# Look-ups issued twice in some slots of two passes, and the last batch's output in two banks with its sums on VectorE

## The edit

In step 2 (batch 0) the look-ups of slots 1 to 4 issue their four matmuls twice, with the same operands and the same target. In step 33 (batch 31) the look-ups of all slots but 3 and 4 do so. The last batch's output (step 34) goes to two banks of the ring, one for each half of the nodes: the matmuls on x and on mean and std of both halves come ahead of the wait for the maxima, the two on the maxima behind it, and ScalarE copies each half on its own. The last batch's scaled sums and its final product move from GpSimd to VectorE.

```diff
             if "Z" in at and f == Z_SLOTS[0]:
-                order.append(("z", at["Z"]))
+                order += [("z", at["Z"])] + [("z", B)] * (at["Z"] == B - 1)
...
-            def look_up(b, c, f):
+            def look_up(b, c, f, times=1):
...
-                for r in range(2 * f, 2 * f + 2):
-                    for j in range(TILES):
-                        rows = slice(ROWS * j, ROWS * (j + 1))
-                        last = pe.matmul(ps_main[(c + f) % 2][:, j, r % 2, :], tableT[c % 2][rows, r, :],
-                                         hot[c % 2][rows, hot_place(r), :], start=True, stop=True)
+                for i in range(times * TILES * 2):
+                    r, j = 2 * f + i // TILES % 2, i % TILES
+                    rows = slice(ROWS * j, ROWS * (j + 1))
+                    last = pe.matmul(ps_main[(c + f) % 2][:, j, r % 2, :], tableT[c % 2][rows, r, :],
+                                     hot[c % 2][rows, hot_place(r), :], start=True, stop=True)
...
+            def z_last(b, c):
+
+                take_bank("z", B)
+                wait(pe, s_copied, copied("msT", b + 1))
+                out = [bank("z", b + t)[:, 0:J * D] for t in range(H)]
+                for t in range(H):
+                    pe.matmul(out[t], xT[c % 4][:, t, 0:P], w_x[:].rearrange("d j o -> d (j o)"), start=True, stop=False)
+                    pe.matmul(out[t], msT[c % 4][:, t, :], w_ms[:].rearrange("d j o -> d (j o)"), start=False, stop=False)
+                wait(pe, s_fold, 2 * (b + 1))
+                for t in range(H):
+                    pe.matmul(out[t], best[c % 2][:, t * P:(t + 1) * P], w_mx[:].rearrange("d j o -> d (j o)"),
+                              start=False, stop=True).then_inc(s_z_ps, 1)
...
-                        look_up(m, c - 2, f)
+                        look_up(m, c - 2, f, 2 if m == 0 and f in (1, 2, 3, 4) or m == B - 1 and f not in Z_SLOTS else 1)
...
-                    if "Z" in has and f in Z_SLOTS:
+                    if "Z" in has and f in Z_SLOTS and n < B - 1:
                         z_nodes(n, c - 3, Z_SLOTS.index(f))
+                    if "Z" in has and f == Z_SLOTS[1] and n == B - 1:
+                        z_last(n, c - 3)
...
+            def z_copy_last(b, c):
+                wait(act, s_y, 3 * (b - 1))
+                for t in range(H):
+                    wait(act, s_z_ps, b + t + 1)
+                    nc.scalar.activation(z[c % 2][:, t].rearrange("p j o -> p (j o)"), bank("z", b + t)[:, 0:J * D], ACT.Copy) \
+                        .then_inc(s_copied, 1)
...
+            def scaled_sum_last(b, c):
+                wait(dve, s_copied, copied("z", b + 2))
+                wait(dve, s_y, 3 * b)
+                scale = scaler[:, bass.ds(H * b, H), :].unsqueeze(3).to_broadcast([P, H, 2, D])
+                nc.vector.tensor_tensor(zs[:], z[c % 2][:, :, 1:3, :], scale, ALU.mult).then_inc(s_y, 1)
+                wait(dve, s_y, 3 * b + 1)
+                nc.vector.tensor_tensor(y1[:], z[c % 2][:, :, 0, :], zs[:, :, 0, :], ALU.add).then_inc(s_y, 1)
+                wait(dve, s_y, 3 * b + 2)
+                wait(dve, s_res, b - 1)
+                nc.vector.tensor_tensor(y[c % 2][:], y1[:], zs[:, :, 1, :], ALU.add).then_inc(s_y, 1)
+
+            def normalise_last(b, c):
+                wait(dve, s_rstd, b + 1)
+                wait(dve, s_out[c % 2], half(b, c) - 16)
+                wait(dve, s_res, b)
+                nc.vector.tensor_tensor(result[c % 2][:], y[c % 2][:], rstd[:, c % 2, :].unsqueeze(2).to_broadcast([P, H, D]),
+                                        ALU.mult).then_inc(s_res, 1)
...
+                    if "Z" in has and r == 7 and n == B - 1:
+                        scaled_sum_last(n, c - 3)
+                    if "Y" in has and r == 7 and o == B - 1:
+                        normalise_last(o, c - 4)
...
-                if "Y" in has:
+                if "Y" in has and s - 4 < B - 1:
                     normalise(s - 4, c - 4)
-                if "Z" in has:
+                if "Z" in has and s - 3 < B - 1:
```

More of the change, by code:

```diff
@@ L643, in one_step @@
                         adjT_copy(p, c)
-                    if "Z" in has and f == Z_SLOTS[1]:
+                    if "Z" in has and f == Z_SLOTS[1] and n < B - 1:
                         z_copy(n, c - 3)
+                    if "Z" in has and f == Z_SLOTS[1] and n == B - 1:
+                        z_copy_last(n, c - 3)
                     if "Y" in has and f == Z_SLOTS[0]:
```

## The program it belongs to

```python
h_mod = einsum('bnme,ed->bnmd', concat([h_i, h_j]), W_pre) + b_pre   # = p[n] + q[m]
mean, std = masked mean and root of variance of h_mod over the neighbours m of n
mx = max(where(mask, h_mod, -1e9), axis=2)
mn = min(where(mask, h_mod, 1e9), axis=2)
m = concat([mean, mx, mn, std])
amp = m * (log(deg + 1) / 4.86)
att = m * (4.86 / log(deg + 1))
out = concat([x, m, amp, att]) @ W_post + b_post
return layernorm(x + out)
```

## Baseline

| | before |
|---|---|
| median of the runs | 650.37 us |
| the profiled execution | 650.17 us |
| its span | 648.3 us |
| mean granted clock of TensorE | 0.953 |
| busy: TensorE, VectorE, ScalarE, GpSimd | 578.2, 581.9, 515.6, 450.3 us |

### Its profile

The page is one execution under the profiler, slowest core; times in us unless marked ns, Lnnn a source line. Parts: engine busy times, 40 slices in busy tenths (PEclk is TensorE's granted clock), DMA queues, the critical chain, the costliest instruction groups (busy, mean ns, idle before and its releaser), DMA issues.

```text
span 648.3 us, 13635 instructions
## 1 busy us (share of the span) xinstructions
PE 578.2 (89%) x4419; PEld 422.7 (65%) x4419; DVE 581.9 (90%) x905; ACT 515.6 (80%) x1130; POOL 450.3 (69%) x657
## 2 busy tenths in 40 slices
PE   3889899999998999999999999999999999999974
PEld 2567666676666766666767666666666666667653
DVE  3986999999999799999999999999999999999984
ACT  3667888888887789888888888888888898888831
POOL 4750989999998366688666666787666666886712
PEclk9985999999997799999999999999999999999965
DMA  7720020310000000010010000000000000000000
GB/s 225 258 87 4 18 90 2 111 26 25 26 5 26 22 25 25 5 27 25 21 26 26 25 27 8 22 26 22 26 26 26 25 26 5 27 4 3 6 4 13
DMA packets 20120, 23.13 MB, mean 36 GB/s; under 512 B 3412, under 2 KB 11732, under 8 KB 20052
## 3 DMA queue, kind: packets, MB, share of 16 engines
q1 hardware_dynamic: 20052, 22.26, 11.5%
HBM read 20.15 MB, written 2.10 MB: 34 GB/s over the span
## 4 chain that ended last, share of the span: by engine, by line
DVE 40%; PE 29%; issue 16%; ACT 13%; SPq 1%; DVEq 0%; DMA 0%; POOL 0%; POOLq 0%
DVE acc L689 29%; ACT hot L553 9%; PE ps_ring L419 9%; PE ps_main L458 8%; DVE acc L694 7%; PE ps_ring L439 5%; ACT tableT L559 3%; DVE table L678 3%; PE ps_q L395 3%; PE ps_ring L466 2%; PE ps_ring L428 1%; DVE best L706 1%; PE ps_ring L479 0%; PE ps_ring L475 0%; PE ps_ring L402 0%
## 5 line engine op out<-in xcount | busy, mean ns | idle before, releaser
L553 ACT ACTIVATE hot<-ps_ring,hot_bias 128x512 fp32r<-128x512 f32 x416 | 265.1, 685 | 61.9 <-PE ps_ring L419 61.6
L689 DVE TENSOR_TENSOR acc<-ps_main,acc 128x1024 f32<-128x1024 f32 x192 | 234.2, 1220 | 39.8 <-PE ps_main L458 38.4
L458 PE MATMUL ps_main<-hot,tableT 64*128 64x256 f32 x1664 | 229.9, 341 | 29.1 <-DVE acc L694 19.5
L694 DVE TENSOR_TENSOR acc<-ps_main,acc 128x512 f32<-128x512 f32 x384 | 234.9, 679 | 4.5 <-PE ps_main L458 4.0
L458 PEld LDWEIGHTS ps_main<-hot,tableT 64*128 64x128 f32 x1664 | 141.3, 193 | 81.6 <-DVE acc L694 27.1
L850 POOL CAST parts<-table 128x832 fp32r<-128x832 f32 x64 | 56.1, 876 | 119.1 <-DVE best L706 116.8
L852 POOL TENSOR_TENSOR parts<-table,parts 128x832 fp32r<-128x832 f32 x64 | 125.7, 1965 | 5.2
L419 PE MATMUL ps_ring<-mask,sign 128*128 128x256 bf16 (+1 forms) x832 | 114.9, 285 | 11.3 <-ACT hot L553 7.4
L559 ACT ACTIVATE tableT<-ps_ring 128x512 fp32r<-128x512 f32 (+1 forms) x224 | 120.9, 573 | 0.5
L428 PE MATMUL ps_ring<-ident_r,parts 128*128 128x128 f32 x832 | 115.1, 261 | 6.2 <-POOL parts L852 1.1
L428 PEld LDWEIGHTS ps_ring<-ident_r,parts 128*128 128x128 f32 x832 | 89.1, 145 | 33.5 <-issue 27.9
(11 more groups left out here) (86 smaller groups left out, 640.3 us busy)
## 6 DMA issues: line engine op xcount, KB each, us to landing
adj_in<-in_adj_dram SPq DMA_DIRECT2D x32, 256.0 KB, 2.6
adj_all<-in_adj_dram SPq DMA_DIRECT2D x8, 1024.0 KB, 6.1
x_in<-in_x_dram SPq DMA_DIRECT2D x32, 64.0 KB, 2.5
out_dram<-result SPq DMA_DIRECT2D x32, 64.0 KB, 1.5
sign_f<-in_sign_dram SPq DMA_DIRECT2D x1, 832.0 KB, 4.4
w_ms<-in_L_gnn_W_post_dram SPq DMA_DIRECT2D x2, 48.0 KB
w_mx<-in_L_gnn_W_post_dram SPq DMA_DIRECT2D x2, 48.0 KB
w_fold<-in_L_gnn_W_post_dram SPq DMA_DIRECT2D x2, 48.0 KB
```

The costliest lines, as they stand in the source:

```text
L458: last = pe.matmul(ps_main[(c + f) % 2][:, j, r % 2, :], tableT[c % 2][rows, r, :], hot[c % 2][rows, hot_place(r), :], start=True, stop=True)
L553: nc.scalar.activation(hot[c % 2][:, 2 * f:2 * f + 2, :], bank("hot", FILLS * b + f)[:].rearrange("p (a n) -> p a n", a=2), ACT.Relu, bias ...
L689: nc.vector.tensor_tensor(a, ps_main[(c + r) % 2][:], a, ALU.max).then_inc(s_acc, 1)
L694: nc.vector.tensor_tensor(a, ps_main[(c + r) % 2][:, j], a, ALU.max).then_inc(s_acc, 1)
```

## A guess before measuring

VectorE's chain of maxima was taken to bound the kernel at TensorE's full clock, TensorE at half. First pass 4.5, last pass 1.6 and end 2.6 summed to 8.7 us, so 641.5 us; range 637 to 647 us.

## On the chip

Change in run time: -1.1%.

| | before | after |
|---|---|---|
| median of the runs | 650.23 us (649.25 to 651.79, 4 runs) | 642.89 us (641.54 to 645.76, 4 runs) |
| the profiled execution, its span | 650.17, 648.3 us | 643.77, 642.0 us |
| mean granted clock | 0.953 | 0.972 |

The ratio is 0.9891 (95% interval 0.9856 to 0.9926): 1.1% faster. Later the change was measured again, beside 21 runs of the kernel before: 642.00 against 649.30 us, ratio 0.9911 (0.9882 to 0.9939).

A forecast was written before the change was run, and what follows sets the result against it.

The forecast's parts named there:

- If this keeps the clock at full, the first pass gets back 4.5 us: First pass, 50 to 65 us: at full clock VectorE regains 5.35 us of idle time, less normal idling, so 4.5 us.
- 4.5 us lost and 646 us: First pass: if the clock falls there anyway, the 4.5 us are lost and the time is 646 us.
- A second look-up behind the first costs little: Thin stretches of both passes: repeating a look-up costs little, as VectorE takes 1.23 us a round.
- The last pass, 1.6 us: Output slots of the last pass: full clock halves the matmuls behind waits of 0.80 and 1.71 us; 1.6 us gained.
- three doubled look-ups at the start: Start of the last pass: three doubled look-ups stand there, a deduction that leaves the pass's gain at 1.6 us.
- The end, 2.6 us: Tail, whatever the clock does: 1.8 us from output matmuls and copies, 0.8 us from sums and last product.
- the 1.4 that were forecast for a half clock: Last output matmuls and copy, 639.41 to 642.86 us: 1.4 us saved, or 2.3 at full clock, say 1.8.
- The way to slower: Clock falls in both passes; eleven doubled look-ups over 1.3 us each add 3 to 4 us, ScalarE delayed: 653 us, chance 0.04.

## Afterwards

### Why the prediction was right, and where its largest term was not

**The main cause.** The change gave 7.3 us by medians, some 6 by means. Its main cause is two parts that stand in every profile and come to 4.3 us: the last pass of maxima, where doubled look-ups keep TensorE at full clock over the output matmuls, and the shorter way from the last maximum to the end. The last pass of maxima took 15.1 to 15.6 us in the four profiles with its look-ups doubled, and 17.4 to 17.7 us in the four with single ones: 2 us. From the last maximum to the end it was 6.9 to 7.1 us in the six that keep the change's output and sums, and 9.3 and 9.4 us in the two that don't: 2.3 us. The other 1.5 to 3 us are what is left of the measured gain. The first pass is the only other place that the change touches, but they are not pinned to it: its time differs from one execution to the next, and so does a stretch near 200 us that the change doesn't touch, by up to 3.5 us.

**"If this keeps the clock at full, the first pass gets back 4.5 us": the step that failed.** The size was right for the case named. In one profile with doubled look-ups the clock held, and the first batch's maxima were done at 59.0 us against 63.4 before, 4.4 us earlier. But the doubled look-ups did not reliably hold it: in the change's own profile the clock fell at 46.5 us instead of 45, came back at 57 instead of 62, and the term was 2.0 us. The prediction knew only a clock that holds or 4.5 us lost and 646 us; a clock that fell for 10 us instead of 17 lost about half. Over four profiles with doubled look-ups the last maximum of the first batch began at 58.2, 59.0, 61.3 and 61.4 us; over three with single ones at 61.7, 63.4 and 64.0; the half clock behind the thin stretch lasted 0, 0, 10.2 and 10.2 us with doubled look-ups and 13.7, 17.1 and 20.5 with single ones. So the profiles speak for some 3 us. By the runs the term is smaller and not settled. Added alone to the kernel before, the four doubled look-ups gave 0.8 us between the means and 1.5 between the medians (ratio 0.9985, 0.9958 to 1.0011). The change without them took 646.25 us, 3.4 and 4.2 us above the two medians of the change, which were measured at other times (2.2 us by means); added to the kernel that had only the new end, they gave nothing (645.24 against 645.40 us).

No run shows what decides whether the clock holds. Near 200 us, where the work was the same in all eight profiles, it was at half for 6.8 to 17.1 us. Nor did TensorE's busy time in the thin 5 us decide it: with doubled look-ups the clock held at 3.52 and 3.78 us busy and fell at 3.98. The Trainium skill (TensorE: Matmul & The Clock Gate, What's actually happening) says that the chip's look at TensorE's activity is free-running and does not restart with the kernel. That agrees with what is seen here: the same doubled look-ups met a fall in one execution and none in another, and the kernel before spread over 644.1 to 652.0 us in 46 runs. That this is the reason was not tested.

**"A second look-up behind the first costs little": nearly.** In the last pass it cost VectorE 0.6 us: five whole rounds took 6.54 us, where their lengths alone before were 6.33, and once the clock had fallen ten half rounds took 6.48 instead of 6.05 us. At the start of the first pass the doubled look-up of slot 1 stood on the path: its eight matmuls took 1.22 us, and the first round of maxima began at 39.80 us instead of 39.03. Not all of that is its cost, as the clock came up later too: with slot 1 single and the clock late the round began at 39.34, so the second look-up cost 0.46 us. With slot 1 single and slots 2 to 5 issued three times, TensorE was busy 4.62 us of the thin 5, the clock held, and six runs lay within 3 us, at a mean of 641.3 us against the change's 643.2. More work put where the gaps are seems to be the better form; ten runs against six, with medians 0.14 us apart, don't settle it.

**The last pass, 1.6 us: right, 1.88.** Both waits of VectorE behind the output slots, 0.80 and 1.71 us, went to nothing, as TensorE ran those matmuls at full clock; 0.21 us were given back in the whole rounds and 0.43 us later, when the clock fell at 626.8 us in spite of doubled look-ups. The 0.9 us that the prediction took off for three doubled look-ups at the start are not to be seen: from batch 29's last maximum to batch 30's it was 16.43 us against 16.41. So the time came out near the forecast partly by luck, one deduction standing for another. TensorE was busy only 1.07 us of the 2 between 624 and 626 us, for a doubled look-up at full clock is 0.74 us of a round of 1.33. The doubled look-ups did not hold the clock through the pass; they moved its fall from 621.9 us, ahead of the two slots where it had cost something, to 626.8, behind them.

**The end, 2.6 us: 2.2.** From the last maximum to the end of ScalarE's copy it was 3.93 us and is 2.49, so 1.44: the 1.4 that were forecast for a half clock, and it was half. The three sums and their hand-over took 1.67 us on GpSimd and 1.08 on VectorE, 0.6, and the last product brought 0.16. With every look-up single the end was as short, 6.9 us, so it owes nothing to the doubled look-ups.

**The time.** 8.7 us were forecast, 7.3 measured, 642.89 us beside 641.5; the last pass and the end came to 4.3 us where 4.2 were forecast, so what is missing is what the first pass did not give of its 4.5. The way to slower, each doubled look-up longer than a round at half clock, did not come about: eight matmuls at half clock filled 1.22 to 1.27 us, not more than 1.3, and cost 0.4 us there where 3 to 4 were feared.

**What stays open.** The runs of two kernels that share the new end and single look-ups in the first pass, and differ only in the last pass, did not show its 2 us (646.25 with doubled look-ups, 645.40 without): in the profiles their first passes differed by 2.3 us the other way and the thirty passes behind by 3.5, and a kernel's runs spread over 5 to 8 us. A second such pair does differ: the change itself, at 642.89 and 642.00 us, and the change with the last pass single, at 645.24, but these were measured at different times. So the 2 us rest on eight profiles more than on the times. Taken by the times, the new end alone gave 3.7 us, either set of doubled look-ups beside it nothing, and both sets together 2 us more by means and 3 by medians, though that compares different times. The profiles give 2.3 us for the end and 2 for the last pass; why the times divide the gain otherwise is open.

### What to carry to other kernels

Filler matmuls paid here where the clock would have fallen just ahead of a stretch that TensorE bounds; price them by the stretch behind, not by the length of the half clock, and put them into gaps rather than ahead of the first result that another engine waits for. Where a clock falls in one execution and not in the next, one profile is one draw: split the span by marks and compare the pieces over all the profiles there are, pieces that no edit touches too: they show how large a difference chance alone makes. At the end of a kernel, work through what follows the last result: one output in two halves and the short sums on the faster engine gave as much as all the clock did in the last pass, and gave it each time.

### What the runs showed of the hardware

- A half clock costs much less than half its length when another engine shares the bound: 17 us at half clock in the first pass before cost 4.4 us against an execution where it held (of a kernel with four look-ups doubled).
- The clock fell without a long gap. In the kernel before, between 40 and 45 us TensorE was busy 2.73 us of 5, with no gap over 0.83 us, and it then stayed at half for 17 us although TensorE was shown busy without a break.
- The same work met different clocks. Near 200 us, where no edit changed anything, the clock was at half for between 6.8 and 17.1 us in the eight profiles.
- The clock column can say 1.00 where TensorE ran at half. The changed kernel's window (first fence; the two lines of the timeline under it) says 1.00, yet eight matmuls of the neighbour sums in it took 1.91 us (1.06 at full clock, at 58.68) and the doubled look-up right behind 1.22 us (0.74 at full):

```profile
36.00:39.00 3.00, 3.00 (x17) 2.73 (x18) 0.94 (x6) 1.82 (x4) 0.00 (x0) 1.00 0.00 0
```

```profile
36.53 1.91 PE L439 MATMUL ps_ring<-pq,adjT 128*128 128x128 f32 x8
...
38.37 1.22 PE L458 MATMUL ps_main<-hot,tableT 64*128 64x256 f32 x8
```

In the profile of the change run again the same window reads 0.50, and the neighbour sums took 1.92 us in it:

```profile
36.00:39.00 3.00, 3.00 (x23) 2.61 (x23) 1.04 (x4) 1.00 (x5) 0.84 (x2) 0.50 0.00 0
```

The durations agree between the two profiles where the clock column does not, so near the start of these traces they are the better guide.
